# Moving the split of the expert weights from GpSimd to ScalarE and VectorE in an audio tower with a mixture of experts

### What does this kernel compute?

```python
h = tokens(x)                                   # patches times W, plus b
h = h + attention(layernorm(h))
# h = h + ffn(layernorm(h)):
comb = zeros(N, 64); comb[top 42 of softmax(logits)] = softmax(top values)
a = gelu(einsum('td,edh->teh', xt, w1) + b1, approximate=False)
y = einsum('teh,ehd->ted', a, w2) + b2
out = einsum('ted,te->td', y, comb)
```

### Which lines change?

For experts 2 to 63, ScalarE rounds the weights after the first chunk's rounding of an odd step (c == 1), and VectorE subtracts ahead of the multiply of the last chunk of the same step (c == 2). GpSimd keeps experts 0 and 1, which are split ahead of the loop.

```diff
 # GpSimd
-            with pool.Fori(0, EX2) as i:
-                for slot in range(2):
-                    split(2 * i + 2 + slot, slot, i + 1)
 # ScalarE
+            def round_weights(e, slot, use):
+                act.wait_ge(w_loaded[slot], 32 * (use + 1))
+                act.wait_ge(down_done, (e - 1) * 2 * NG)
+                act.activation(w_hi[:, slot, :], w_raw[:, slot, :], ACT.Copy).then_inc(w_hi_done, 1)
...
-            def step(n, gs, first, early, q=None):
+            def step(n, gs, first, early, q=None, after=None):
...
                     else:
                         high(n * NG + c - 1, c - 1, gs, not early)
+                    if c == 1 and after is not None:
+                        round_weights(*after)
 # VectorE
+            def low_weights(e, slot):
+                dve.wait_ge(w_hi_done, e + 1)
+                dve.tensor_tensor(w_lo[:, slot, :], w_raw[:, slot, :], w_hi[:, slot, :].bitcast(F32),
+                                  ALU.subtract).then_inc(w_split, 1)
...
-            def step(n, q, loaded, first, e=None):
+            def step(n, q, loaded, first, e=None, after=None):
                 for c in range(NG):
+                    if c == 2 and after is not None:
+                        low_weights(after, 1 - q // 2)
                     if c == 1 and q % 2 == 0 and e is not None:
                         hidden_biases(e + 1, 1 - q // 2)
                     mul(n * NG + c, c, q % 2, q // 2, ...)
                     if c:
                         low(n * NG + c - 1, c - 1, q % 2)
...
                 for q in range(4):
-                    step(4 * i + q, q, 16 * i, False, 2 * i + q // 2)
+                    step(4 * i + q, q, 16 * i, False, 2 * i + q // 2, 2 * i + 1 + q // 2 if q % 2 else None)
```

More of the change, by code:

```diff
@@ L390, in _, with split @@
             pool.memset(v_all, 0.0).then_inc(at_s["wv"], 1)
[L393 to L400, removed]
+            def split(e, slot):
+                pool.wait_ge(w_loaded[slot], 32)
                 pool.tensor_copy(w_hi[:, slot, :], w_raw[:, slot, :]).then_inc(w_hi_done, 1)
@@ L404, in split @@
                                    ALU.subtract).then_inc(w_split, 1)
-            split(0, 0, 0)
+            split(0, 0)
             pool.tensor_tensor(quarter_mask[:, :], head_mask[:, 0:4], head_mask[:, 4:8], ALU.add).then_inc(s_const, 1)
@@ L475, in _ @@
             pool.wait_ge(s_tok, GROUPS)
-            split(1, 1, 0)
+            split(1, 1)
             low_part(Z - 1)
@@ L1069, in _ @@
             step(2, 0, False, False)
-            step(3, 1, False, False)
-            with act.Fori(1, HALVES // 4) as i:
+            step(3, 1, False, False, None, (2, 0, 1))
+            AFTER = [None, 1, None, 2]
+            with act.Fori(1, HALVES // 4 - 1) as i:
                 for q in range(4):
-                    step(4 * i + q, q % 2, False, False, q)
+                    step(4 * i + q, q % 2, False, False, q, (2 * i + AFTER[q], AFTER[q] % 2, i + AFTER[q] // 2) if AFTER[q] else None)
+            i = HALVES // 4 - 1
+            for q in range(4):
+                step(4 * i + q, q % 2, False, False, q, (E - 1, 1, i) if q == 1 else None)
             high(HALVES * NG - 1, NG - 1, 1, True)
@@ L1297, in _ @@
             for n in range(4):
-                step(n, n, None, n == 0, n // 2)
+                step(n, n, None, n == 0, n // 2, 2 if n == 3 else None)
             with dve.Fori(1, HALVES // 4 - 1) as i:
                 for q in range(4):
-                    step(4 * i + q, q, 16 * i, False, 2 * i + q // 2)
+                    step(4 * i + q, q, 16 * i, False, 2 * i + q // 2, 2 * i + 1 + q // 2 if q % 2 else None)
             for q in range(4):
                 n = HALVES - 4 + q
-                step(n, q, 16 * (n // 4), False, n // 2 if q < 2 else None)
+                step(n, q, 16 * (n // 4), False, n // 2 if q < 2 else None, E - 1 if q == 1 else None)
             low(HALVES * NG - 1, NG - 1, 1)
```

### Where does the old version spend its time?

The page is one execution under the profiler, slowest core; times in us unless marked ns, Lnnn a source line. Parts: engine busy times, 40 slices in busy tenths (PEclk is TensorE's granted clock), DMA queues, the critical chain, the costliest instruction groups (busy, mean ns, idle before and its releaser), DMA issues.

```text
span 1271.5 us, 21776 instructions
## 1 busy us (share of the span) xinstructions
PE 1240.5 (98%) x6812; PEld 1033.2 (81%) x6812; DVE 1106.1 (87%) x1358; ACT 951.6 (75%) x1453; POOL 342.6 (27%) x326
## 2 busy tenths in 40 slices
PE   6999998899999999999999999999999999999998
PEld 6888885588888888888888888888888888888886
DVE  3457778699999999999999999999999999999997
ACT  3456655688888888888888888888888888888886
POOL 2345556022222222222222222222222222222220
PEclk8999998899999999999999999999999999999999
DMA  8322101333333333333333333333333333333331
GB/s 196 87 71 65 38 2 43 93 112 111 111 108 111 111 111 111 111 111 111 111 111 111 111 111 111 111 111 111 111 111 111 111 111 111 111 111 111 111 103 48
DMA packets 44992, 129.72 MB, mean 102 GB/s; under 512 B 4960, under 2 KB 32928, under 8 KB 36896
## 3 DMA queue, kind: packets, MB, share of 16 engines
q1 hardware_dynamic: 44708, 128.52, 31.2%
q10 hardware_dynamic: 252, 0.77, 0.3%
HBM read 127.01 MB, written 2.26 MB: 102 GB/s over the span
## 4 chain that ended last, share of the span: by engine, by line
PE 89%; DVE 5%; DMA 2%; issue 1%; ACT 1%; POOL 1%; SPq 0%; DVEq 0%; ACTq 0%; POOLq 0%
PE ps L797 14%; PE ps L787 13%; PE ps L788 13%; PE ps L786 13%; PE ps L799 13%; PE ps L798 13%; PE ps L527 1%; PE ps L511 1%; PE ps L528 1%; PE ps L529 1%; DMA gbuf<-in_x 1%; PE ps L535 1%; PE ps L624 1%; PE ps L542 1%; PE ps L612 1%
## 5 line engine op out<-in xcount | busy, mean ns | idle before, releaser
L1031 ACT ACTIVATE gbuf<-ps,b_col 128x512 f32<-128x512 f32 (+1 forms) x768 | 511.1, 666 | 200.3 <-PE ps L788 200.0
L1276 DVE TENSOR_TENSOR gbuf<-gbuf,cbuf 128x1024 f32<-128x1024 f32 (+1 forms) x384 | 511.5, 1332 | 71.4 <-ACT gbuf L1031 58.1
L1283 DVE TENSOR_TENSOR parts_lo<-gbuf,parts_hi 128x1024 fp32r<-128x1024 f32 (+1 forms) x384 | 475.1, 1238 | 6.1 <-ACT parts_hi L1040 6.1
L1040 ACT ACTIVATE parts_hi<-gbuf 128x1024 fp32r<-128x1024 f32 (+1 forms) x384 | 389.7, 1015 | 6.0 <-DVE gbuf L1276 6.0
L797 PE MATMUL ps<-parts_lo,w_hi 128*128 128x512 f32 (+1 forms) x768 | 300.0, 391 | 1.7 <-DVE parts_lo L1283 1.5
L786 PE MATMUL ps<-x_lo,w_hi 128*128 128x512 f32 (+1 forms) x768 | 293.7, 382 | 2.6 <-ACT gbuf L1031 2.4
L787 PE MATMUL ps<-x_hi,w_lo 128*128 128x512 f32 (+1 forms) x768 | 295.3, 385 | 0.0
L788 PE MATMUL ps<-x_hi,w_hi 128*128 128x512 f32 (+1 forms) x768 | 294.7, 384 | 0.0
L799 PE MATMUL ps<-parts_hi,w_hi 128*128 128x512 f32 (+1 forms) x768 | 293.5, 382 | 0.0
L798 PE MATMUL ps<-parts_hi,w_lo 128*128 128x512 f32 (+1 forms) x768 | 292.9, 381 | 0.0
L400 POOL TENSOR_TENSOR pool_tick<-eps_cols 128x1 f32<-128x1 f32 x62 | 12.0, 193 | 766.2 <-PE ps L799 766.2
(11 more groups left out here) (139 smaller groups left out, 847.7 us busy)
## 6 DMA issues: line engine op xcount, KB each, us to landing
cbuf<-comb_scratch SPq DMA_DIRECT2D x62, 1472.0 KB, 6.4
w_raw<-in_L_ffn_w SPq DMA_DIRECT2D x128, 128.0 KB, 5.9
gbuf<-in_x SPq DMA_DIRECT2D x30, 256.0 KB
gbuf<-in_x SPq DMA_DIRECT2D x30, 112.0 KB
cbuf<-comb_scratch SPq DMA_DIRECT2D x4, 512.0 KB, 4.5
out_y<-cbuf SPq DMA_DIRECT2D x5, 256.0 KB, 2.8
W_raw<-in_L_tok_W SPq DMA_DIRECT2D x1, 1024.0 KB, 5.7
cbuf<-comb_scratch SPq DMA_DIRECT2D x2, 448.0 KB, 4.6
```

The lines of the kernel that those rows point to most:

```text
L1031: act.activation(gbuf[:, gs, s:s + m], ps[:, 6 + t % 2, 0:m], ACT.Gelu, bias=b1_col[:, b, :]).then_inc(gelu_done, 1)
L1040: act.activation(g_hi[:, gs, s:s + n], gbuf[:, gs, s:s + n], ACT.Copy).then_inc(hi_done, 1)
L1276: dve.tensor_tensor(gbuf[:, gs, s:s + n], gbuf[:, gs, s:s + n], cbuf[:, cs, s:s + n], ALU.mult).then_inc(mul_done, 1)
L1283: dve.tensor_tensor(g_lo[:, gs, s:s + n], gbuf[:, gs, s:s + n], g_hi[:, gs, s:s + n].bitcast(F32), ALU.subtract).then_inc(lo_done, 1)
```

### How long did it take before?

| | |
|---|---|
| Median of 3 runs | 1274.07 us (1273.46 to 1274.29) |
| Profiled execution, its own time | 1273.59 us |
| Its span | 1271.5 us |
| TensorE matmul busy | 1240.5 us (98%) |
| VectorE busy | 1106.1 us (87%) |
| ScalarE busy | 951.6 us (75%) |
| GpSimd busy | 342.6 us (27%) |
| Share of TensorE in the chain that ended last | 89% |

### What did the forecast say?

The prediction took TensorE to set the pace of the expert loop. A stall of 62 x 0.94 = +58 us, less 10 us from GpSimd's splits, gave +48 us: 1322 us, between 1306 and 1334 us.

### What happened to the run time?

Run time went up by 4.1%.

| | before | after |
|---|---|---|
| Median | 1273.76 us (1272.87 to 1274.29) | 1326.14 us (1325.8 to 1327.03) |
| Span of the profiled execution | 1271.5 us | 1324.4 us |
| TensorE matmul busy | 1240.5 us | 1247.7 us |
| VectorE busy | 1106.1 us | 1063.5 us |
| ScalarE busy | 951.6 us | 984.7 us |

The ratio is 1.0413, with a 95% interval of 1.0395 to 1.0431. The change costs 52.4 us. VectorE is busy for 43 us less than before, although it took work over.

The account below looks back on a forecast made before the run.

Parts of the forecast that it names:

- TensorE sets the pace, and waits at the even step: Start of the next even step: TensorE waits for the weights' low part, which VectorE reaches only when TensorE needs it.
- The other way that the forecast left open: Odd step: VectorE, free of GpSimd, reaches the weights over a microsecond earlier, no stall, 1264 us; faster by over 0.2%: 0.05.
- Length of the new instruction: VectorE's subtraction of 512 weight columns in the odd step takes about 0.68 us and ends near 707.4.
- The loss per expert: TensorE at the start of the next even step loses 0.85 to 1.0 us per expert, taken as 0.94 us.
- The term of 58 us: TensorE's stall at the even step over the whole loop: 62 x 0.94 = +58 us.
- The gain from GpSimd's absence: Odd step: without GpSimd's splits a low-part matmul no longer takes 0.40 instead of 0.23 us; 62 x 0.17 = about 10 us.
- ScalarE's rounding does no harm: Odd step: the rounding, about 0.6 us behind an activation, is in time and delays only one GELU, hidden in the stall.

### Why was the prediction right, and 4 us low?

The change cost 52.4 us (1273.76 to 1326.14 us) because VectorE forms the low part of the next expert's weights behind the multiply of chunk 1 and the subtraction of chunk 0, and by then TensorE, which sets the pace, is already at the expert's first matmul. In the trace of after that matmul waits 47.4 us in all for this result. With the same two instructions one chunk earlier the kernel took 1262.34 us.

- **TensorE sets the pace, and waits at the even step.** Right. The forecast read VectorE's place from an undisturbed step of before: the subtraction of chunk 0 ends 0.18 us after TensorE has begun the next step (706.74 against 706.56), so VectorE only then comes to the weights. In the trace of after that subtraction ends at 721.28, 0.19 us after the matmul was due (721.09). The other way that the forecast left open, VectorE more than a microsecond earlier once GpSimd is gone, did not come: the multiply of chunk 1 starts 2.17 us ahead of the due time (718.92), against 2.18 us in the undisturbed step.
- **Length of the new instruction.** The forecast got 0.68 us from the 1024- and 896-column subtractions (their rounded rows, 1.22 and 1.09 us, give 0.70 us); it measured 0.686 us. The Trainium skill, page VectorE: DVE Perf Modes, section on the TRN2 errata, has a formula for an fp32 `tensor_tensor` add, (N + 151) / 0.96 ns, which gives 691 ns for 512 columns; the trace agrees within 5 ns, for a subtraction.
- **The loss per expert.** Forecast 0.94 us, and the matmul does start 0.94 us late. That the two agree to the hundredth is luck: 0.94 was a value from inside 0.85 to 1.0 us, and the forecast's own figures, 706.74 + 0.68 + 0.15 - 706.56, give 1.01 us. What they lack is that VectorE starts an instruction 0.08 us before the one ahead of it ends (721.20 against 721.28). What was left out is the matmul behind it, which follows after 0.33 instead of 0.23 us. With it the loss is 1.04 us, 62 x 1.04 = 64 us; measured between the changed kernel and the one with both instructions earlier, 1326.14 - 1262.34 = 64 us. The term of 58 us was 6 us too small. The sum, 1322 against 1326 us, was only 4 us low because its other part erred the other way by 2 us: without the loss the kernel took 1262.34 us, where the forecast had 1264 us.
- **The gain from GpSimd's absence.** Forecast 62 x 0.17 = 10 us. With GpSimd's split cut to one column in the kernel before, and nothing else, the time fell from 1272.99 to 1262.51 us, 10.5 us. In the trace of before, the matmul on the low part of chunk 2 starts 0.05 us late and the next one 0.11 us more. VectorE's multiply had taken 2.16 us beside GpSimd's subtraction, against 1.23 us alone. The Trainium skill, page SBUF — State Buffer, sections Who interferes with whom and Summary: rules for kernel authors, states that a VectorE instruction with two SBUF inputs contends with a GpSimd instruction that reads SBUF, and that the later one blocks until the other is finished. The trace agrees both ways: the multiply that started during GpSimd's subtraction ended 1.09 us after it, and that subtraction, 1.27 us alone, had itself ended 1.15 us after the VectorE instruction during which it started.
- **ScalarE's rounding does no harm.** Right for this kernel: with the rounding alone one chunk earlier it took 1324.73 us. It is not free wherever VectorE waits for it. With the subtraction of the weights ahead of that of chunk 0, the time was 1297.41 us with the late rounding and 1277.24 us with the early one.
- **Work or place.** The forecast had no term for VectorE's and ScalarE's added time as such, and needed none: the kernel with both instructions early does the same work and is 10.7 us faster than the kernel before the change in the runs made side by side (1262.34 against 1272.99 us, ratio 0.9916, 0.9899 to 0.9932). Cut to one column at its late place, VectorE's instruction takes 0.15 us and the kernel still 1291.66 us, so 29 of the 64 us stay with the place alone.

### What carries over to other kernels?

Before moving an instruction to an engine that works in order, read from the trace when that engine reaches the new place, and when the consumer needs the result: 0.69 us of work cost 64 us at one place and nothing that can be seen one chunk earlier. Look at every result that the consumer takes from that engine near the boundary, since whatever is put in front of the second one delays it. A good place is one where the engine waits anyway: one chunk earlier VectorE stood idle for 0.49 us until a GELU was done, and the subtraction of the weights filled that; the multiply behind it started 2.15 us instead of 2.17 us ahead of the matmul.

### What did the runs show of the hardware?

- Where TensorE stops for a result of VectorE, the loss is larger than the late start: the following matmul comes 0.32 to 0.34 us behind the late one instead of 0.23 us, at each late result shown here. The late matmul starts 0.14 to 0.15 us after VectorE's instruction ends where it waits for the weights' low part, and 0.05 us after where it waits for a chunk's low part (709.14 to 709.19, 716.60 to 716.65, 712.73 to 712.78).
- VectorE's instruction on 128 x 1 elements takes 0.15 us, on 128 x 512 elements 0.69 us. ScalarE rounds 128 x 512 elements in 0.62 us. GpSimd took 0.61 us for it ahead of the loop, and 1.45 us on average over the kernel before, where VectorE works beside it.
- VectorE and GpSimd held each other up: GpSimd's subtraction took 2.15 us in the loop and 1.27 us ahead of it, VectorE's multiply 2.16 us beside it and 1.23 us alone. GpSimd's two instructions, 3.6 us per expert, kept VectorE busy for 73.6 us more over the run (1106.1 us, against 1032.5 us where GpSimd splits one column), of which 10.5 us reached the end.
